# Experts' down product: tokens as the stationary operand, 512 weight columns moving, result turned in blocks

**Profile.** The page is one execution under the profiler, slowest core; times in us unless marked ns, Lnnn a source line. Parts: engine busy times, 40 slices in busy tenths (PEclk is TensorE's granted clock), DMA queues, the critical chain, the costliest instruction groups (busy, mean ns, idle before and its releaser), DMA issues. The chain is left out here.

```text
span 2763.7 us, 35920 instructions
## 1 busy us (share of the span) xinstructions
PE 2559.4 (93%) x13746; PEld 1660.8 (60%) x13746; DVE 1097.1 (40%) x2329; ACT 587.9 (21%) x1113; POOL 447.4 (16%) x388
## 2 busy tenths in 40 slices
PE   5889989999999999998999989999999659999998
PEld 4676745555554444444555559657855448877886
DVE  7996041100265566553422249007622312222222
ACT  1322112111013333332310014103301112222222
POOL 0000000000016666674000000000000012222222
PEclk8999999999999999999999999999999779999999
DMA  2002020210000000103011121000003465234444
GB/s 81 2 2 58 12 56 27 69 32 25 0 1 1 1 1 1 35 1 85 0 35 40 69 63 26 9 0 12 18 1 115 152 241 182 91 97 173 176 180 154
DMA packets 55243, 160.61 MB, mean 58 GB/s; under 512 B 12808, under 2 KB 38915, under 8 KB 52067
## 3 DMA queue, kind: packets, MB, share of 16 engines
q1 hardware_dynamic: 44398, 94.80, 9.7%
q0 software_dynamic: 10720, 64.07, 8.0%
HBM read 124.97 MB, written 37.39 MB: 59 GB/s over the span
## 5 line engine op out<-in xcount | busy, mean ns | idle before, releaser
L608 PE MATMUL job_banks<-F,weights 128*128 128x417 f32 (+1 forms) x1020 | 362.6, 517 | 9.4 <-DVE F L1725 5.1
L608 PEld LDWEIGHTS job_banks<-F,weights 128*128 128x128 f32 x1020 | 194.3, 191 | 175.5 <-issue 172.6
L1786 DVE TENSOR_REDUCE R<-job_banks 125x1 f32<-125x417 f32 x360 | 194.1, 586 | 146.4 <-PE job_banks L930 145.8
L930 PE MATMUL job_banks<-R,F 64*125 64x417 f32 x720 | 167.9, 545 | 23.6 <-DVE R L1819 11.0
L794 PE MATMUL job_banks<-F,hstage 125*128 125x100 bf16 x2160 | 137.4, 218 | 29.8 <-DVE F L1644 21.4
L608 PE MATMUL job_banks<-R,F 125*128 125x417 f32 (+1 forms) x444 | 158.6, 512 | 1.8 <-ACT F L1215 1.2
L964 PE MATMUL job_banks<-F,R 64*125 64x417 f32 x720 | 157.5, 514 | 1.9 <-DVE R L1786 1.9
L1179 PEld LDWEIGHTS job_banks<-kstage,R 128*128 128x128 f32 x1344 | 154.2, 194 | 5.0 <-DVE kstage L2084 1.5
L1179 PE MATMUL job_banks<-kstage,R 128*128 128x128 f32 x1344 | 154.4, 277 | 1.1 <-DVE kstage L2084 1.1
L1083 PE MATMUL job_banks<-weights,F 128*125 128x192 f32 x800 | 146.3, 331 | 6.8 <-DMA TC<-in_gat_w 3.9
L1191 PE MATMUL job_banks<-R,weights 128*128 128x384 f32 x448 | 146.8, 486 | 0.0
(11 more groups left out here) (377 smaller groups left out, 3496.7 us busy)
## 6 DMA issues: line engine op xcount, KB each, us to landing
R<-in_down SPq DMA_DIRECT2D x4, 3072.0 KB, 12.0
R<-in_up SPq DMA_DIRECT2D x4, 3072.0 KB, 20.7
F<-in_down SPq DMA_DIRECT2D x4, 3072.0 KB, 11.3
F<-in_up SPq DMA_DIRECT2D x4, 3072.0 KB, 18.9
weights<-in_wqkv SPq DMA_DIRECT2D x12, 384.0 KB, 3.0
R<-in_gat_wt POOLq DMA_DIRECT2D x1, 4608.0 KB, 14.2
X<-in_x SPq DMA_DIRECT2D x1, 3750.0 KB
x_dram<-X POOLq DMA_DIRECT2D x1, 3750.0 KB, 20.2
```

The lines of the kernel that those rows point to most:

```text
L608: mm = nc.tensor.matmul(jp[s][0:m, c, 0:n], lhs(s, k), rhs(k, at, n), start=(k == 0), stop=(k == kts - 1))
L930: nc.tensor.matmul(banks[0:TL, turn_bank(u, ahead) + h, 0:CW], f1[mine, hp, tok(t)], rk[mine, hp, EVEN[c]:EVEN[c] + CW], start=True, stop= ...
L1786: V.tensor_reduce(peaks[:, t, h, c:c + 1], banks[0:TL, bank + h, 0:CW], AX.X, ALU.max).then_inc(S["turn_used"], 1)
```

**Starting point.**

| what | value |
|---|---|
| median of 3 runs | 2768.98 us (2768.79 to 2769.5) |
| profiled execution, its own time | 2765.53 us |
| span of the profile | 2763.7 us, 35920 instructions |
| mean granted TensorE clock | 0.97 |
| PE busy | 2559.4 us (93% of the span) |
| PE weight loads, overlapping PE | 1660.8 us (60%) |
| DVE busy | 1097.1 us (40%) |
| ACT busy | 587.9 us (21%) |
| POOL busy | 447.4 us (16%) |
| records of the down product (R and F weights) | 1344 + 960, so 24 slots |

**Task.**

```python
logits = (_gelu(x @ w1 + b1) @ w2 + b2)
routing = softmax(logits)
topv, topi = top_k(routing, 2)
sparse = one-hot sum of topv, normalised over the experts
z = _gelu(einsum('bsh,ehd->bsed', x, down_w) + down_b)   # the down product
expert_out = einsum('bsed,edh->bseh', z, up_w)           # the up product
moe_out = einsum('bseh,bse->bsh', expert_out, sparse)
x = x + layer_norm(x + moe_out, gamma, beta)
```

**Patch.** The down product now has the token block (`x_feat`) stationary and 512 weight columns (four blocks at a stride) moving: 2 halves of 6 matmuls in place of 48. The tokens come out on the partitions. DVE copies each half from PSUM to `hidden` in SBUF; PE turns it back by four transposes a half into the two PSUM banks `up[0]` and `up[1]`, which are idle in this stage; ACT reads from there. The first half's transposes stand between the third and the fourth matmul of the second half, the second half's behind the transposes of the next slot's rows.

```diff
+        hidden = F0[:, KE * D:KE * D + DE]
...
+                def turn_hidden(c, s):
+                    pe.wait_ge(S[f"hidden_out{c}"], s)
+                    for j in range(4):
+                        tr = nc.tensor.transpose(up[c][:, j * P:(j + 1) * P], hidden[:, (4 * c + j) * P:(4 * c + j + 1) * P],
+                                                 ident[:, :])
+                    tr.then_inc(S[f"hidden_turned{c}"], 1)
+
                 pe.wait_ge(S["x_gathered"], 16)
                 turn_rows()
                 pe.wait_ge(S["route_ready"], 1)
+                down_w = [w.rearrange("p (j k c) -> p j k c", j=KE, k=KD) for w in w_down]
                 for e in range(EXPERTS):
                     h = e % 2
                     pe.wait_ge(S[f"expert_w{h}"], e // 2 * 32 + 32)
                     with pe.Fori(ends[e], ends[e + 1]) as s:
                         pe.wait_ge(S["xt_ready"], s)
-                        for j in range(KE):
+                        for c in range(2):
                             for k in range(KD):
-                                mm = nc.tensor.matmul(jp[0][:, j // 4, j % 4 * P:(j % 4 + 1) * P],
-                                                      w_down[h][:, bass.ts(j * KD + k, P)], x_feat[:, bass.ts(k, P)],
-                                                      start=(k == 0), stop=(k == KD - 1))
-                            if j % 4 == 3:
-                                mm.then_inc(S[f"down_done{j // 4}"], 1)
+                                if c == 1 and k == 3:
+                                    turn_hidden(0, s)
+                                mm = nc.tensor.matmul(jp[0][:, c, :].rearrange("p (j f) -> p j f", j=4), x_feat[:, bass.ts(k, P)],
+                                                      down_w[h][:, 4 * c:4 * c + 4, k, :], start=(k == 0), stop=(k == KD - 1))
+                            mm.then_inc(S[f"down_done{c}"], 1)
                         pe.wait_ge(S["x_gathered"], s * 16 + 16)
                         turn_rows()
+                        turn_hidden(1, s)
                         pe.wait_ge(S["y_ready"], s)
...
# ScalarE
-                                act.wait_ge(S[f"down_done{c}"], s)
+                                act.wait_ge(S[f"hidden_turned{c}"], s)
...
-                                    g = move(z_feat[:, bass.ts(j, P)], jp[0][:, c, j % 4 * P:(j % 4 + 1) * P], ACT.Gelu,
+                                    g = move(z_feat[:, bass.ts(j, P)], up[c][:, j % 4 * P:(j % 4 + 1) * P], ACT.Gelu,
...
# VectorE, at the head of the slot's loop
+                    for c in range(2):
+                        dve.wait_ge(S[f"down_done{c}"], s)
+                        V.tensor_copy(hidden[:, c * (DE // 2):(c + 1) * (DE // 2)], jp[0][:, c, :]).then_inc(S[f"hidden_out{c}"], 1)
                     dve.wait_ge(S["x_turned"], s + 1)
```

More of the change, by code:

```diff
@@ L252, in build @@
                  "stream_ready", "stream_saved", "expert_w0", "expert_w1", "x_gathered", "x_turned", "member_ready",
-                 "xt_ready", "down_done0", "down_done1", "z_ready0", "z_ready1", "slots_ready", "up_done0", "up_done1", "y_ready", "rows_in", "sum_made", "base_made", "base_ready", "gates_ready", "own_member", "save_member", "sum_in", "base_in", "sum_ready",
+                 "xt_ready", "down_done0", "down_done1", "hidden_out0", "hidden_out1", "hidden_turned0", "hidden_turned1", "z_ready0", "z_ready1", "slots_ready", "up_done0", "up_done1", "y_ready", "rows_in", "sum_made", "base_made", "base_ready", "gates_ready", "own_member", "save_member", "sum_in", "base_in", "sum_ready",
                  "sum_saved", "slot_free", "slot_step", "slot_var", "slot_root", "out_ready", "out_saved", "out_stored"]
```

**Forecast.** TensorE was taken to bound the slots: 0.47 us net extra work plus about 0.45 us stall make 0.92 us a slot; 23 slots give 21 us, so 2790 us, range 2782 to 2797.

**Effect.** New time over old: 1.0071, so slower.

The changed kernel takes 2787.49 us (median of 4 runs, 2786.84 to 2789.32) against 2768.89 us of the kernel before (median of 4 runs): the ratio is 1.0071, 95% interval [1.0053, 1.0088], so 18.6 us slower. The profiled execution after took 2787.12 us, with a span of 2785.3 us; the slots are where the two profiles differ.

The account below looks back on a forecast made before the run.

Parts of the forecast that it names:

- TensorE bounds the slots: In the slots, down product, six transposes and up product follow on TensorE without a gap; a slot takes 21.70 us.
- Wider columns save 0.4 us a slot: Down product: 24 records of 512 columns take about 10.3 us in place of 96 records taking 10.72 us.
- Eight transposes cost 0.87 us a slot: Turning the down product's result back: six transposes take 0.65 us, so the eight added on TensorE take 0.87 us.
- The first half's copy hides behind three matmuls: Down product: VectorE's copy of the first half has three matmuls of the second half, 2.6 us, to hide behind.
- the first slot behind the wait for the expert weights: First of 24 slots: its extra time is hidden by TensorE's 30.23 us wait for expert weights, so 23 slots count.
- the second half's Gelu behind four blocks of the up product: Up product: Gelu of the second half has four up blocks to hide behind, as before; no added time.
- Waiting for the second half's copy costs 0.45 us a slot: After the down product: only six transposes hide the 0.69 us copy, so TensorE stalls about 0.45 us.
- The strongest way to no change: In the slots: copy hides behind the transposes, dense long matmuls save the transposes' 0.87 us; about 2769 us, chance 0.05.

**Why the prediction was nearly right.**

The forecast was 2790 us, in a range of 2782 to 2797, and the kernel took 2787.49 us against 2768.89 us before. The main cause is TensorE's own extra work, 0.45 of the 0.80 us by which a slot (one block of 128 tokens of an expert) grew: in the slots TensorE has no free time, and the change trades 96 short records (two for each f32 product) for 24 long ones that save only 0.42 us, and adds eight transposes that cost 0.87 us. The other 0.35 us is a wait for VectorE's copy of the second half of the result.

- **TensorE bounds the slots, so what it issues, and what it waits for, is what counts: held.** From the third slot on TensorE was busy in all of the 466.00 us before. A slot grew from 21.70 to 22.50 us; 23 slots at 0.80 us are 18.4 us, and the measured difference is 18.6 us.
- **Wider columns save 0.4 us a slot: held.** The down product fell from 10.72 to 10.31 us. With the wide product alone, its result left unturned, the slot took 21.28 us and the kernel 2758.62 us, 0.42 us a slot and 11.2 us in all under before. The saving is small because a record is paid by its columns: 112 ns for 128 and 430 ns for 512, against 447 ns for four of 128. The 129 us by which the weight loads' busy time fell were hidden behind the matmuls already. The Trainium skill ("TensorE: Matmul & The Clock Gate", section "Wait — 56ns, not 53.3ns?") gives a warm matmul its columns at 2.4 GHz and a fixed 2.5 ns or so, 55.6 ns for 128 columns and 215.7 for 512; the records here, f32 and at a granted clock of 1.00, take about twice these figures. An estimate from twice the page's figures gives 24 x 13.4 ns = 0.32 us a slot; the rows show 0.41, and they decide.
- **Eight transposes cost 0.87 us a slot: held.** With the wait taken away and the transposes kept (the second half's moved behind the first matmul of the up product), the slot took 22.15 us, and without the transposes 21.28 us: 0.87 us apart, 109 ns each. One transpose of 128 columns costs as much as one record of the old product. Together with the saving that makes 0.45 us a slot lost with no wait at all, 10.3 us of the 18.6 over 23 slots.
- **The first half's copy hides behind three matmuls, the first slot behind the wait for the expert weights, the second half's Gelu behind four blocks of the up product: held.** In the changed kernel the first half's copy ended 1.69 us before the transposes that read it, in one of the 24 slots 0.52 us before. The second half's Gelu ended at 2429.57 us, ahead of the fifth block of the up product near 2430.6 (an estimate: eight records of 323 ns after 2428.06). TensorE still waited 27.01 us for the weights ahead of the second slot, and 23 slots give the whole difference.
- **Waiting for the second half's copy costs 0.45 us a slot: this is the term that was mis-sized. It measured 0.35 us.** With the four transposes moved behind the first matmul of the up product, where the copy had ended 0.41 us before them, the slot fell from 22.50 to 22.15 us and the kernel to 2780.16 us; with them put ahead of the six row transposes, so that nothing hid the copy, the wait rose by 0.72 us a slot and the kernel took 2805.65 us. The forecast let VectorE answer the end of the last matmul as late as ScalarE does, 0.21 us. VectorE's copy starts 0.04 us after that end as the profile models it (2426.78 to 2426.82), and TensorE's next weight load stands 0.05 us behind the copy. The kernel before already showed this: its copy of the turned rows starts 0.04 us after the modelled end of the row transposes (2418.70 to 2418.74). So the answer came 0.17 us sooner than forecast; about 0.05 us within the four transposes, which the forecast did not have, made up for a part of that by luck. The 0.10 us over 23 slots are 2.3 us, nearly all of the 2.5 us between forecast and result.
- **The strongest way to no change, that the copy hides wholly and the long matmuls pay for the transposes: did not come.** Even with the copy hidden, the long matmuls paid for 0.42 of 0.87 us.

What the runs leave open is small: with the wide product alone the kernel was 1.5 us faster than its slots explain, which is inside the spread of its runs (2755.91 to 2763.3 us).

**What to carry to other kernels.**

Where TensorE runs without gaps and its weight loads are hidden, as here, fewer and longer matmuls save little: 17 ns for each four records of 128 columns made into one of 512. Count columns, not instructions or weight-load time. A result that came out the wrong way round was turned here at 128 columns a block, 109 ns each, paid on the same engine in full; compare that with the saving first. A copy that TensorE waits for can cost more than its own duration: a copy of 0.69 us cost 1.07 us a slot with nothing in between, and 0.35 us with 0.65 us of row transposes in between. Moving its reader two records later took that 0.35 us away, some 8 us of the 2787.

**What was not expected of the hardware.**

- VectorE answered a matmul's end sooner than ScalarE did: VectorE's copy began 0.04 us after the modelled end of the last matmul, and TensorE's weight load 0.05 us after the copy (0.12 us with the transposes put ahead of the row transposes, where TensorE stood idle longer); ScalarE's Gelu began 0.20 us after the transposes' modelled end (2428.23 to 2428.43).
- Transposes wedged between the matmuls of an accumulation, and switching to another PSUM bank and back, cost nothing beside their own columns: 0.43 us for four, 109 ns each, as for the six row transposes (0.65 us).
- The granted clock stayed at 1.00 from the third slot on, before and after, that is at 2.4 GHz, with 14 transposes a slot in place of 6 and a wait of 0.35 us in each slot.
